# Making the normal form of eight token tiles on ScalarE instead of VectorE, at two places of a six-stage kernel

## The edit

For k = 1 and k = 3, GpSimd makes the shift -mean times RS beside RS (two more instructions per tile, `BIAS`), ScalarE writes the normal form as RS times X plus the shift in one activation, just ahead of the copy of the tile before, and VectorE writes none. The other four fronts keep VectorE's normal form.

```
+        BIAS = sb("BIAS", [P, 2, NT])
...
+        def by_act(k):
+            return k in (1, 3)
+
+        def act_normal(eng, k, i):
+            eng.wait_ge(s_rstd, NT * k + i + 1)
+            eng.activation(HS[k][0][:, i, :], X[:, i, :], ACT.Identity, bias=BIAS[:, 1, i:i + 1],
+                           scale=RS[:, i:i + 1]).then_inc(s_h, 1)
...
-                if 0 <= n - lag < NT:
+                if 0 <= n - lag < NT and not by_act(k):
                     i = n - lag
                     eng.wait_ge(s_rstd, NT * k + i + 1)
                     eng.tensor_scalar(HS[k][0][:, i, :], X[:, i, :], MV[:, i, 0:1], RS[:, i:i + 1],
...
                 link(eng.tensor_scalar(VE[:, j:j + n], MV[:, j:j + n, 1], EPS, None, ALU.add))
+                if by_act(k):
+                    eng.tensor_scalar(BIAS[:, 0, j:j + n], MV[:, j:j + n, 0], -1.0, None, ALU.mult)
+                    link(eng.tensor_tensor(RS[:, j:j + n], VE[:, j:j + n], MH[:, j:j + n], ALU.pow))
+                    eng.tensor_tensor(BIAS[:, 1, j:j + n], BIAS[:, 0, j:j + n], RS[:, j:j + n], ALU.mult).then_inc(s_rstd, n)
+                    continue
...
-            for i in range(NT):
-                act_front(eng, k + 1, i)
+            for n in range(NT + 1):
+                if n < NT:
+                    act_normal(eng, k + 1, n)
+                if n >= 1:
+                    act_front(eng, k + 1, n - 1)
```

## What the kernel has to compute

```
def _layernorm(x, axis=-1, eps=1e-05):
    m = jnp.mean(x, axis=axis, keepdims=True)
    v = jnp.var(x, axis=axis, keepdims=True)
    return (x - m) / jnp.sqrt(v + eps)

x = L0_attn_x
x = x + 0.5 * ffn0(_layernorm(x))
x = x + attn0(_layernorm(x))      # normal form k = 1
x = x + 0.5 * ffn0(_layernorm(x))
x = x + 0.5 * moe(_layernorm(x))  # normal form k = 3: gate logits, top 2 of 8, experts
x = x + attn1(_layernorm(x))
x = x + 0.5 * moe(_layernorm(x))
```

## The kernel as it stood

| | before |
|---|---|
| median of 3 runs | 1244.46 us |
| the profiled execution's own time | 1242.31 us |
| its span | 1240.5 us |
| PE busy | 1152.3 us (93%) |
| DVE busy | 866.3 us (70%) |
| ACT busy | 352.7 us (28%) |
| POOL busy | 147.9 us (12%) |
| share of the chain that ended last | PE 80%, DVE 9%, DMA 4%, issue 2%, ACT 2% |
| front of k = 1, first update to last copy | 41.7 to 60.4 us |
| front of k = 3, first update to last gate logits | 151.7 to 178.3 us |

### Profiler output for the unedited kernel

How to read it: one execution, slowest core, us unless ns; L and a number is a source line. 1 busy time by engine, 2 the same in 40 slices (tenths; PEclk the granted TensorE clock), 3 DMA queues, 4 the chain that set the end, 5 groups by cost and what they waited for, 6 DMA issues and landing times.

```text
span 1240.5 us, 28148 instructions
## 1 busy us (share of the span) xinstructions
PE 1152.3 (93%) x9930; PEld 521.7 (42%) x9930; DVE 866.3 (70%) x2483; ACT 352.7 (28%) x746; POOL 147.9 (12%) x223
## 2 busy tenths in 40 slices
PE   6799987999999999899899999999979899999992
PEld 3478563443333333444344444444624333333330
DVE  5832675877777774578889999942458678777754
ACT  5444610001010101322176777784110010101010
POOL 2220011011010101344000000000110010101010
PEclk9899979999999999999999999999899999999996
DMA  9100433158723436418704333006741655616566
GB/s 359 59 2 1 158 137 130 37 184 287 259 98 96 167 124 211 180 62 180 170 3 87 53 53 53 2 2 251 301 177 36 246 176 189 216 36 215 168 204 251
DMA packets 63668, 174.33 MB, mean 141 GB/s; under 512 B 9885, under 2 KB 16627, under 8 KB 61351
## 3 DMA queue, kind: packets, MB, share of 16 engines
q1 hardware_dynamic: 55471, 150.60, 37.5%
q0 software_dynamic: 5760, 18.88, 4.3%
q10 hardware_dynamic: 2296, 3.05, 0.7%
HBM read 785.47 MB, written 22.03 MB: 651 GB/s over the span
## 4 chain that ended last, share of the span: by engine, by line
PE 80%; DVE 9%; DMA 4%; issue 2%; ACT 2%; SPq 1%; POOL 0%; POOLq 0%; ACTq 0%; DVEq 0%
PE PS L1123 30%; PE PS L1142 14%; PE PS L1648 6%; PE PS L1635 5%; PE PS L1613 5%; PE PS L837 3%; PE PS L822 2%; PE PS L1675 2%; PE PS L1563 2%; PE PS L602 2%; DVE PS L1771 2%; PE PS L1568 1%; PE PS L586 1%; PE PS L1638 1%; DMA HH<-in_w 1%
## 5 line engine op out<-in xcount | busy, mean ns | idle before, releaser
L1123 PE MATMUL PS<-arena 128*32 128x400 f32 x3456 | 397.4, 502 | 8.1 <-DMA HH<-in_w 4.2
L1123 PE MATMUL PS<-HH,arena 128*32 128x400 f32 x1152 | 396.7, 502 | 0.0
L1123 PEld LDWEIGHTS PS<-arena 128*32 128x32 f32 x3456 | 147.3, 111 | 246.9 <-issue 238.8
L1313 DVE STREAM_TRANSPOSE arena<-arena 32x192 f32<-32x192 f32 x576 | 211.4, 367 | 7.2
L1771 DVE CUSTOM_DVE_ANT_0 PS<-PS,U 128x128 f32<-128x128 f32 (+7 forms) x256 | 186.7, 786 | 15.4 <-PE PS L1613 15.0
L1142 PE MATMUL PS<-arena 128*32 128x512 f32 x1512 | 192.3, 592 | 4.0 <-DVE arena L1313 4.0
L1291 DVE STREAM_TRANSPOSE arena<-arena 32x128 f32<-32x128 f32 x544 | 164.7, 303 | 16.7 <-DMA arena<-h_scratch,RT 8.8
L1718 ACT ACTIVATE arena<-PS 128x512 f32<-128x512 f32 (+3 forms) x384 | 160.1, 512 | 54.9 <-PE PS L1638 48.2
L1196 ACT ACTIVATE arena<-PS 128x400 f32<-128x400 f32 x72 | 36.2, 504 | 422.3 <-PE PS L1123 422.2
L1297 DVE TENSOR_TENSOR arena<-arena,PS 128x400 f32<-128x400 f32 x72 | 40.9, 571 | 128.6 <-ACT arena L1196 128.5
L1123 PEld LDWEIGHTS PS<-HH,arena 128*32 128x32 f32 x1152 | 126.1, 111 | 0.0
(11 more groups left out here) (258 smaller groups left out, 1253.2 us busy)
## 6 DMA issues: line engine op xcount, KB each, us to landing
arena<-in_w SPq DMA_DIRECT2D x456, 800.0 KB
arena<-in_w2a SPq DMA_DIRECT2D x266, 768.0 KB
HH<-in_w SPq DMA_DIRECT2D x152, 800.0 KB
HH<-in_w2a SPq DMA_DIRECT2D x38, 768.0 KB
arena<-split_scratch SPq DMA_DIRECT2D x96, 128.0 KB, 6.3
arena<-y_scratch SPq DMA_DIRECT2D x24, 256.0 KB, 5.3
split_scratch<-arena SPq DMA_DIRECT2D x8, 768.0 KB, 4.8
arena<-in_wqkv SPq DMA_DIRECT2D x3, 1024.0 KB, 6.3
```

Of the source, the lines that this page charges most:

```text
L1123: mm = eng.matmul(PS[SR * j:SR * j + SR, 2 * hf + m, 0:FH], XBT[:, u, c, SR * j:SR * j + SR], W13[j][:, c // 2, m, c % 2, hf * FH:(hf + 1) ...
L1313: tr = eng.transpose(ACT_T[SR * b:SR * b + SR, u, :, rows], src[:, :, SR * b:SR * b + SR])
```

## Timing with the edit

New time over old: 0.9965, so close to no change.

The changed kernel took 1240.54 us (median of 21 runs, 1235.44 to 1247.22) against 1245.96 us of the kernel before in its 21 runs (1239.39 to 1249.39). The ratio is 0.9965 with a 95% interval of 0.9951 to 0.9979: faster by 2.6 to 6.1 us, most likely by 4.4 us. Single runs of one kernel differ by more than that, so a difference between two profiled spans (here 1240.5 and 1236.4 us) is evidence only where one can point to the instructions that make it.

A forecast was written before the change was run, and what follows sets the result against it. The prediction put both fronts on the chain that ended last, VectorE pacing k = 1 and TensorE alone ending k = 3: 1244.4 - 1.3 - 3.3 = 1239.8 us. Range: 1236.3 to 1243.2 us in 8 of 10 cases.

The forecast's parts named there:

- The total: Whole kernel: 1244.4 us less 1.3 us and 3.3 us from the two fronts, 1239.8 us.
- Within 0.5%: Whole kernel: time changes by no more than 0.5% either way, chance 0.63; faster by more 0.31, slower by more 0.06.
- The k = 3 front, 3.3 us forecast as earlier work for TensorE: k = 3 front: two tiles of transposes and logits move from slow to fast clock, filling 3.3 us of TensorE idle time.
- the forecast range for this term: k = 3 front: gain of 2 to 4.6 us possible, as the clock falls, around 3.3 us.
- The argument: k = 3 front: normal forms come earlier, and so does the update of tile 4 that gates the last product.
- The k = 1 front, 1.3 us forecast: k = 1 front: last moments come 1.8 us earlier; last copy ends near 59.1 instead of 60.4 us.
- The single prices: k = 1 front: GpSimd 1.3 us a tile, the last two queueing; ScalarE's scaled and shifted copy 0.71 to 0.80 us.
- both lie on the chain that ended last, so what they lose the kernel loses.: Both fronts, some 45 us of the span: time saved in them, 1.3 and 3.3 us, shortens the whole kernel.
- The way to the other side: GpSimd's four instructions take 2.3 us a tile; k = 1 front ends 3 us later, k = 3 gains nothing: 1247.5 us.

## Afterwards

### Why the prediction was right or wrong

The main cause of the measured 4.4 us is the k = 3 front, the end of one stage interleaved with layer norm, transposes and gate logits of the next. There TensorE alone sets the last 9 us (12 before), transposing tiles and multiplying for the gate at 1.2 GHz, 2.46 us a tile; with normal forms coming earlier from ScalarE it had done one tile more before the clock fell (44 products left in that stretch instead of 56), and the front took 23.81 instead of 26.54 us. With the k = 3 normal forms alone on ScalarE the kernel took 0.9975 of the time before (0.9952 to 0.9999), 3 us less, and its front 21.71 us. With the k = 1 normal forms alone it took 1.0005 of it (0.9986 to 1.0024).

- **The total.** Forecast was 1239.8 us, 4.6 us less; measured 1240.54 us, a ratio that stands for 4.4 us less. "Within 0.5%" held. That the sum fits this closely is partly luck: 1.3 us of it came from a front whose gain the kernel did not keep, and in the two profiles the fronts and what lies between them make 2.8 us, inside the interval of 2.6 to 6.1 us.
- **The k = 3 front, 3.3 us forecast as earlier work for TensorE.** The mechanism, tiles moved from the slow clock into TensorE's idle time, was right, and the term somewhat large for this trace: 2.73 us. Two sizes in it were off and in part made up for each other: one tile moved where two were forecast, and a tile took 2.46 us out of the slow stretch, so that two would have made 4.9 us and not 3.3. The front had begun at half clock (second and third update 2.54 us apart instead of 1.49). Where it began at full clock, in the run with k = 3 alone, two tiles moved and 4.8 us were gained; the forecast range for this term, 2 to 4.6 us, spans nearly what was seen.
- **Who earns it.** The argument took the gain both from earlier normal forms and from updates that no longer wait behind them. With VectorE still writing every normal form of k = 3 for nobody, the front took 23.88 us, 2.7 us less than before, and the kernel 0.9972 of the time. With the work left on VectorE and only written two tiles behind instead of three, the front took 24.68 us (ratio 0.9987, 0.9968 to 1.0005). So earliness, by itself, is the larger part in the traces of the k = 3 front.
- **The k = 1 front, 1.3 us forecast.** In the front itself 1.0 us was gained (18.73 to 17.75 us), the last copy ending at 59.27 us for the 59.1 forecast. The single prices held: GpSimd 1.32 us a tile for 1.3 estimated, with a queue for the last two tiles; the activation 0.81 us for 0.71 to 0.80. The last moments came 2.0 us earlier, counted from the first update, for 1.8 forecast, but the way from them to the last copy grew by 1.0 us, where the sum had room for 0.5.
- **The step that failed: "both lie on the chain that ended last, so what they lose the kernel loses."** For k = 1 the kernel kept next to nothing. The time from the front's first update to the attention's first products with the values fell only from 22.99 to 22.95 us. The quicker front had TensorE through its products with U sooner (8.4 us behind the first update instead of 10.1), with only a tile's transposes every 1.5 to 1.9 us after them: from 8.7 to 12.7 us behind the first update it was busy for 1.96 of 4.00 us, before for 2.63. Its clock fell 3.4 us sooner, counted from the first update (first transposes of 1.11 us at 53.19 us, before of 1.09 us at 56.75), and was 0.67 instead of 1.00 in the 6 us behind the front. In the 4 us right ahead of the fall it was busy for 2.16 us, before for 1.36, so the busy time alone does not tell when the clock falls. The attention's first eight products then took 4.02 instead of 2.39 us.

  From the last copy to the first update of the k = 3 front it was 91.3 us in the four of all eight profiles with a clock of 1.00 behind the k = 1 front, and 92.2 to 92.7 us in the four with a lower one. With k = 1 alone on ScalarE the ratio was 1.0005 (0.9986 to 1.0024); with TensorE's idle time filled by three products a tile that nobody reads the clock stayed at 1.00, the time to the first products with the values fell to 21.26 us and the ratio to 0.9984 (0.9968 to 0.9999). The Trainium skill, "TensorE: Matmul & The Clock Gate", section "What's actually happening", says that the gate follows how busy the engine has been; the runs on the k = 1 front with and without the filling products agree. By the busy time of a profile alone the k = 3 front does not: there the clock fell behind 14.29 busy of 14.58 us and stayed at 0.50 through 9.23 us without a gap.
- **What stays open.** That low clock is not the change's alone: it also followed the k = 1 front in two of the five profiles in which VectorE wrote its normal forms, and in both in which ScalarE did and nothing filled TensorE's gaps. The earlier fall does go with earlier normal forms: counted from the first update the clock fell at 11.1 to 11.7 us in all three profiles that had them and no filling (twice from ScalarE, once from VectorE two tiles behind), and at 15.0 to 15.1 us in all four with VectorE three tiles behind. But one of those four, with GpSimd's extra instructions alone, still had a clock of 0.52 behind its front. How often it is low in either kernel is not settled, so neither is the k = 1 share of the gain; the difference between both fronts (0.9965) and k = 3 alone (0.9975) is inside the intervals. Nor is it settled whether the k = 1 change costs time in the k = 3 front: in the profiles that front took 23.81 us with both changed against 21.71 with k = 3 alone, and 28.23 with k = 1 alone against 26.54 before, and each time the longer one began at half clock. With the filling products it took 26.36 us.
- **The way to the other side, GpSimd as the limit (four instructions of 0.57 us a tile, 1247.5 us).** It did not come. Only the power took 0.57 us, the other three about 0.2 each. With GpSimd's extra instructions alone and everything else as before the ratio was 1.0006 (0.9988 to 1.0023).

### What to carry to other kernels

When work moves to an idle engine, ask first when its consumer gets its input, and only then how many microseconds the busy engine is spared: here the same work, only ordered one tile earlier, shortened the k = 3 front by 1.9 of the 2.7 us. Where TensorE waits at the end of one stage and works alone in the next, look at the granted clock on both sides of the seam; a front made quicker than TensorE can fill may hand its gain to a slow start, and a few useless products were cheap here. A gain under half a per cent is read from the traces, with many timed runs beside them, and not from one span.

### What the runs showed of the hardware that was not expected

- The same unchanged front differs by almost 2 us from profile to profile with the clock at its start: the k = 3 front of VectorE's normal forms took 26.54 us in the kernel before, 26.36 us with the k = 1 forms on ScalarE and TensorE's gaps filled, and 28.23 us with the k = 1 forms alone on ScalarE, where the second and third updates were 2.42 us apart instead of 1.49.
- In the k = 3 front the first transposes at a lowered clock started 13.0 to 15.4 us behind the first update in every profile, also where TensorE had been busy for 14.29 of the 14.58 us before. A tile moved ahead of them took its full 2.46 us out of the half-clock stretch (11.69 us, 9.23 with one tile moved, 6.77 with two), since its 1.28 us at full clock fell into idle time, and a tile moves whole or not at all. With VectorE's normal forms only ordered one tile earlier none moved; there the front gained 1.9 us by coming to the same four tiles sooner.
- GpSimd's tiny instructions grow while VectorE runs a two-scalar instruction from SBUF to SBUF: with its extra instructions alone added, the power took 0.88 us instead of 0.56 in one tile, the shift 0.51 instead of 0.19 in three. The Trainium skill, "GPSIMD Engine Reference", section "Specifications", says that GpSimd shares its SBUF interfaces with VectorE; the trace agrees, and in the changed k = 1 front, where VectorE has no such instruction, the eight powers all take 0.56 or 0.57 us.
